# A graph and routing kernel: order of the first projections, where the edge weights' row factor is applied, and the routing chain

**Profiler page.** The page is one execution under the profiler, slowest core; times in us unless marked ns, Lnnn a source line. Parts: engine busy times, 40 slices in busy tenths (PEclk is TensorE's granted clock), DMA queues, the critical chain, the costliest instruction groups (busy, mean ns, idle before and its releaser), DMA issues.

```text
span 507.2 us, 9248 instructions
## 1 busy us (share of the span) xinstructions
PE 446.9 (88%) x2871; PEld 371.5 (73%) x2871; DVE 394.9 (78%) x830; ACT 296.3 (58%) x836; POOL 192.0 (38%) x157
## 2 busy tenths in 40 slices
PE   4189999999998999998889899799999946999992
PEld 1067888888877887986777777698987745788881
DVE  6859989999978886979999999678459774456652
ACT  0497566666662324975887778855335562466540
POOL 0188887788886887810000000000000008255321
PEclk9789999999999999999999999899999857999995
DMA  7980000000000000022000000000006964233210
GB/s 193 294 297 3 1 3 3 3 2 2 2 2 3 3 1 3 2 68 118 1 3 1 2 3 1 2 1 1 0 1 230 421 217 118 77 115 108 68 62 15
DMA packets 15778, 31.09 MB, mean 61 GB/s; under 512 B 7686, under 2 KB 8317, under 8 KB 14709
## 3 DMA queue, kind: packets, MB, share of 16 engines
q1 hardware_dynamic: 9237, 23.21, 13.6%
q0 software_dynamic: 6496, 7.31, 7.4%
HBM read 24.90 MB, written 7.38 MB: 64 GB/s over the span
## 4 chain that ended last, share of the span: by engine, by line
PE 48%; DVE 24%; ACT 10%; issue 8%; DMA 5%; SPq 3%; POOL 1%; DVEq 0%; POOLq 0%; ACTq 0%
PE banks L539 25%; DVE s_hot L1225 9%; PE banks L849 6%; ACT row_1h L1519 4%; PE banks L721 3%; DVE s_one L1209 3%; DMA rec<-in_x 3%; SPq L381 3%; PE banks L714 2%; PE banks L610 2%; PE banks L840 2%; DMA x_rows<-factors 1%; PE banks L573 1%; PE banks L702 1%; DVE stat L1296 1%
## 5 line engine op out<-in xcount | busy, mean ns | idle before, releaser
L461 POOL DMA_INDIRECT slots<-record,row_i x118 | 154.8, 1312 | 64.7 <-issue 64.7
L472 POOL DMA_INDIRECT rec<-x_rows,get_i x17 | 20.0, 1174 | 202.8 <-DMA x_rows<-factors 197.9
L702 PE MATMUL banks<-d_hot,s_hot 128*128 128x251 bf16 x648 | 80.2, 275 | 4.7 <-DVE s_hot L1225 4.4
L1575 ACT ACTIVATE adj<-banks x108 | 60.4, 585 | 22.2 <-PE banks L702 18.6
L702 PEld LDWEIGHTS banks<-d_hot,s_hot 128*128 128x128 bf16 x648 | 55.0, 97 | 15.1 <-issue 6.0
L539 PE MATMUL banks<-w_hi,xT_hi 128*125 128x512 f32 (+1 forms) x160 | 59.5, 372 | 0.8 <-DVE bia L1059 0.4
L539 PE MATMUL banks<-w_lo,xT_hi 128*125 128x512 f32 (+1 forms) x160 | 58.5, 366 | 0.0
L539 PE MATMUL banks<-w_hi,xT_lo 128*125 128x512 f32 (+1 forms) x160 | 58.5, 366 | 0.0
L1490 ACT ACTIVATE q_sb<-q_sb,hmax 125x64 f32<-125x64 f32 x80 | 26.7, 335 | 36.3 <-DVE hmax L1078 36.3
L1225 DVE TENSOR_TENSOR s_hot<-s_one,parts 128x1024 bf16<-128x1024 bf16 (+2 forms) x84 | 47.9, 623 | 0.0
L539 PEld LDWEIGHTS banks<-w_hi,xT_hi 128*125 128x125 f32 x160 | 29.7, 185 | 7.1 <-issue 1.6
(11 more groups left out here) (300 smaller groups left out, 1071.7 us busy)
## 6 DMA issues: line engine op xcount, KB each, us to landing
w_raw<-in_w2f SPq DMA_DIRECT2D x4, 1024.0 KB, 9.4
w_raw<-in_wqkv SPq DMA_DIRECT2D x3, 1024.0 KB, 18.9
rec<-in_x SPq DMA_DIRECT2D x2, 1120.0 KB
x_rows<-rec SPq DMA_DIRECT2D x10, 224.0 KB
w1a<-in_w1f SPq DMA_DIRECT2D x1, 2048.0 KB, 8.6
w1b<-in_w1f SPq DMA_DIRECT2D x1, 2048.0 KB, 16.5
b_sb<-in_b2f SPq DMA_DIRECT2D x1, 2048.0 KB, 22.9
slots<-record,row_i POOLq DMA_INDIRECT x118, 2.6
```

Of the source, the lines that this page charges most:

```text
L461: pool.indirect_dma_start(slots, bass.IndirectOffsetOnAxis(ap=row_i[:, c:c + 1], axis=0), record[:, c, :], None).then_inc(slot_st, 16)
L472: pool.indirect_dma_start(rec_c[:, c % RING, :], None, x1_rows, bass.IndirectOffsetOnAxis(ap=get_i[:, c:c + 1], axis=0)).then_inc(ld_rec[c ...
L702: mm = pe.matmul(flat_banks[:, bass.ds(at_in, AW)], s_hot[:, n % DB, i, q, :, j], d_hot[:, n % DB, q, :, j], start=False, stop=(i == WT - ...
L1575: act.activation(adj[:, bass.ds(w, BW2)], flat_banks[0:TP, bass.ds(out_at, BW2)], ACT.Copy).then_inc(win_ok, 1)
```

**Starting point.**

- time, median of 3 runs: 508.72 us (507.92 to 509.42)
- time of the profiled execution: 508.95 us
- its span: 507.2 us
- mean granted TensorE clock: 0.953
- TensorE matmul busy: 446.9 us (88%)
- VectorE busy: 394.9 us (78%)
- ScalarE busy: 296.3 us (58%)
- GpSimd busy: 192.0 us (38%)
- chain that ended last, by engine: TensorE 48%, VectorE 24%, ScalarE 10%, issue 8%, DMA 5%, SyncE's queue 3%

**Task.**

```python
xn = layernorm(x)
# graph branch
exp_e = exp(edge_weight - max(edge_weight, 0))
row_sum = segment_sum(exp_e, src)
atten_e = exp_e / (row_sum[src] + 1e-6)
Mfeat = xn @ Wm + bm
out0 = segment_sum(atten_e[:, None] * Mfeat[dst], src)
out1 = segment_sum(atten_e[:, None] * Mfeat[src], dst)
h = concatenate([out0, out1], -1) @ W1 + b1
h = relu(layernorm(h, gamma, beta))
h = relu(h @ W2 + b2)                     # zero where row_sum == 0
# linear attention branch
q, k, v = softmax(xn @ Wq.T + bq), softmax(xn @ Wk.T + bk), xn @ Wv.T + bv   # by head of 64
mix = ((q @ (k.T @ v)) / (q * k.sum(tokens)).sum(-1) + q) @ Wp.T + bp
x = x + h + mix
# routed experts: one of 8 for each node
xt = layernorm(x)
probs = softmax(xt @ Ws + bs); e = argmax(probs)
x = x + max(probs) * (gelu(xt @ W1[e] + b1[e]) @ W2[e] + b2[e])
```

**Modification.** Four parts. First projections: ScalarE loads the table for the square root ahead of its wait for x; the bias row of the fold is made first and the four fold products stand in four places, two of them between other TensorE work; the second node tile is normed and transposed later; VectorE finishes the first norm before it makes the first low part. Row factor: `adj` is left unscaled; the inward half of `msg` is multiplied by `rinv` instead (two tiles at a time), inward and outward products go to separate columns of a PSUM bank, and the outward one is scaled by `rinv` after its transpose, where the two are added (`comb`). Routing: the scan writes exclusive and inclusive ends in one array, a multiply and an add become one operation, the sum writes whole numbers directly, and the gather's indices are made before the scatter's. Order: the first high and low part of the second expert matrices are made ahead of the logits, and the first chunk's `up` runs before the second chunk's transpose. Left out below are the declarations of `hido`, `comb`, `ends` and the semaphores, and one memset of `ends`.

```diff
@@ -298,6 +301,10 @@
...
     return bank[3 + w][:, 0:WIN]
+
+def hid_to(w):
+
+    return bank[3 + w][:, 256:256 + WIN]
@@ -475,6 +483,7 @@
...
         gather(c)
+    pool.wait_ge(id_ok, 2)
@@ -509,18 +518,23 @@
...
     pe.wait_ge(ld_fold, 16)
-    for m in range(KD):
-        for k in range(2):
-            mm = pe.matmul(bank[(5, 7)[m // 2]][:, m % 2 * MD:(m % 2 + 1) * MD].rearrange("p (a n) -> p a n", a=2),
-                           wmt[:, k, m * 128:(m + 1) * 128], w1g[:, :, k, :],
-                           start=(k == 0 and m % 2 == 0), stop=(k == 1), skip_group_check=True)
-    mm.then_inc(fold_ps, 1)
...
     mm.then_inc(fold_ps, 1)
+
+    def fold_turn(m):
+        for k in range(2):
+            mm = pe.matmul(bank[(5, 7)[m // 2]][:, m % 2 * MD:(m % 2 + 1) * MD].rearrange("p (a n) -> p a n", a=2),
+                           wmt[:, k, m * 128:(m + 1) * 128], w1g[:, :, k, :],
+                           start=(k == 0 and m % 2 == 0), stop=(k == 1), skip_group_check=True)
+        if m % 2 == 1:
+            mm.then_inc(fold_ps, 1)
+
+    fold_turn(0)
+    fold_turn(1)
@@ -556,6 +570,9 @@
...
                             (w_hi[:, k, a:a + n], w_lo[:, k, a:a + n])) for k in range(KD)]).then_inc(done, 1)
+            if t == 0 and b == 3:
+                fold_turn(3)
+                x_turn(1)
@@ -575,8 +592,9 @@
...
     x_turn(0)
+    fold_turn(2)
     for t in range(NT):
-        if t + 1 < NT:
+        if 1 <= t < NT - 1:
@@ -718,15 +736,18 @@
...
         for w in range(NW):
-            pe.matmul(hid_at(w), msg[:, t, GH:MD], adjw[:, t, w, 0:WIN], start=(t == 0),
-                      stop=False, skip_group_check=True)
+            mm = pe.matmul(hid_at(w), msg[:, t, GH:MD], adjw[:, t, w, 0:WIN], start=(t == 0),
+                           stop=(t == NT - 1), skip_group_check=True)
+        if t == NT - 1:
+            mm.then_inc(in_ps, 1)
...
     for t in range(NT):
-        pe.wait_ge(even_ok if t % 2 == 0 else odd_ok, t // 2 + 1)
...
             adj_turn(t, part_)
+        if t % 2 == 0:
+            pe.wait_ge(in_ok, t // 2 + 1)
@@ -734,11 +755,13 @@
...
+        if w >= 1 and half_ == 0:
+            pe.wait_ge(hidi_ok, w)
...
             cols = slice(w * WIN, (w + 1) * WIN)
-            pe.matmul(hid_at(w), out_hi[:, j, :], adjT_hi[:, j, cols], start=False, stop=False, skip_group_check=True)
-            pe.matmul(hid_at(w), out_hi[:, j, :], adjT_lo[w][:, j, :], start=False, stop=False, skip_group_check=True)
-            mm = pe.matmul(hid_at(w), out_lo[:, j, 0:GH], adjT_hi[:, j, cols], start=False,
+            pe.matmul(hid_to(w), out_hi[:, j, :], adjT_hi[:, j, cols], start=False, stop=False, skip_group_check=True)
+            pe.matmul(hid_to(w), out_hi[:, j, :], adjT_lo[w][:, j, :], start=False, stop=False, skip_group_check=True)
+            mm = pe.matmul(hid_to(w), out_lo[:, j, 0:GH], adjT_hi[:, j, cols], start=False,
@@ -746,9 +769,10 @@
...
         if w >= 1:
-            pe.wait_ge(hn_ok, w)
+            pe.wait_ge(comb_ok, w)
         for i in range(2):
-            mm = pe.transpose(bank[0][0:TP, i * GH:(i + 1) * GH], hidc[:, w % 2, i * TP:(i + 1) * TP], ident)
+            pe.transpose(bank[0][0:TP, i * GH:(i + 1) * GH], hidc[:, w % 2, i * TP:(i + 1) * TP], ident)
+            mm = pe.transpose(bank[0][0:TP, (2 + i) * GH:(3 + i) * GH], hido[:, w % 2, i * TP:(i + 1) * TP], ident)
@@ -874,8 +898,8 @@
...
     xs_turn(0)
+    e = up(0)
     xs_turn(1)
-    e = up(0)
@@ -1043,10 +1067,12 @@
...
-    low_part(0)
+    dve.wait_ge(fold_ps, 1)
+    dve.tensor_copy(bias("m"), bank[4][0:TP, 0:MD]).then_inc(fold_ok, 1)
...
     dve.scalar_tensor_tensor(nmr[:, :], mv[:, :, 0], -1.0, rstd[:, :], ALU.mult, ALU.mult).then_inc(rstd_ok, 1)
+    low_part(0)
@@ -1055,8 +1081,6 @@
...
     low_part(1)
-    dve.wait_ge(fold_ps, 2)
-    dve.tensor_copy(bias("m"), bank[4][0:TP, 0:MD]).then_inc(fold_ok, 1)
@@ -1244,16 +1268,16 @@
...
-    def scale_adj(t):
-        a = adjw[:, t, :, 0:WIN]
-        dve.tensor_scalar(a, a, rinv[:, t:t + 1], None, ALU.mult).then_inc(odd_ok, 1)
-
-    scale_adj(1)
+    def scale_in(t):
+        a = msg[:, t:t + 2, GH:MD]
+        dve.tensor_tensor(a, a, rinv[:, t:t + 2].unsqueeze(2).to_broadcast([TP, 2, GH]), ALU.mult).then_inc(in_ok, 1)
+
+    scale_in(0)
...
     for t in range(NT):
-        if t % 2 == 0 and t + 3 < NT:
-            scale_adj(t + 3)
+        if t % 2 == 1 and t + 1 < NT:
+            scale_in(t + 1)
@@ -1265,7 +1289,15 @@
...
         for i in range(2):
-            last = dve.bn_stats(stat[:, 2 * w + i, :], bank[0][0:TP, i * GH:(i + 1) * GH])
+            t = 2 * w + i
+            last = dve.tensor_scalar(comb[:, w % 2, i, :], bank[0][0:TP, (2 + i) * GH:(3 + i) * GH], rinv[:, t:t + 1], None,
+                                     ALU.mult)
+        own_step(last)
+        dve.tensor_tensor(comb[:, w % 2, :, :], comb[:, w % 2, :, :],
+                          bank[0][0:TP, 0:2 * GH].rearrange("p (i n) -> p i n", i=2), ALU.add).then_inc(comb_ok, 1)
+        dve.wait_ge(comb_ok, w + 1)
+        for i in range(2):
+            last = dve.bn_stats(stat[:, 2 * w + i, :], comb[:, w % 2, i, :])
@@ -1278,7 +1310,7 @@
...
             t = 2 * w + i
-            last = dve.tensor_scalar(hid[:, w % 2, i, :], bank[0][0:TP, i * GH:(i + 1) * GH], mv[:, t, 0:1],
+            last = dve.tensor_scalar(hid[:, w % 2, i, :], comb[:, w % 2, i, :], mv[:, t, 0:1],
@@ -1310,6 +1342,12 @@
...
+    def w2_low(i):
+        dve.wait_ge(w2_hi_ok, i + 1)
+        dve.tensor_tensor(piece(w2_lo, i), piece(w2_raw, i), piece(w2_hi, i),
+                          ALU.subtract).then_inc(w2_lo_ok, 1)
+
+    w2_low(0)
@@ -1346,14 +1385,12 @@
...
     own_step(dve.tensor_copy(cnt[:, 0, :], cnt_i[:, 1, :]))
-    own_step(dve.tensor_tensor_scan(cnt[:, 1, :], cnt[:, 0, :], cnt[:, 2, :], 0.0, ALU.add, ALU.add))
-    own_step(dve.tensor_tensor(cnt[:, 3, :], cnt[:, 1, :], cnt[:, 0, :], ALU.subtract))
-    own_step(dve.tensor_scalar(cnt[:, 3, :], cnt[:, 3, :], float(CH), None, ALU.mult))
-    own_step(dve.tensor_tensor(eq[:, :, :], bank[7][0:TP, 0:NT * E].rearrange("p (t e) -> p t e", t=NT),
-                               cnt[:, 3:4, :].to_broadcast([TP, NT, E]), ALU.add))
+    own_step(dve.tensor_tensor_scan(ends[:, 1:E + 1], cnt[:, 0, :], cnt[:, 2, :], 0.0, ALU.add, ALU.add))
+    own_step(dve.scalar_tensor_tensor(eq[:, :, :], ends[:, 0:E].unsqueeze(1).to_broadcast([TP, NT, E]), float(CH),
+                                      bank[7][0:TP, 0:NT * E].rearrange("p (t e) -> p t e", t=NT), ALU.mult, ALU.add))
     own_step(dve.tensor_tensor(eq[:, :, :], eq[:, :, :], oh[:, :, :], ALU.mult))
-    own_step(dve.tensor_reduce(best[:, :], eq[:, :, :], X, ALU.add))
-    own_step(dve.tensor_copy(pos_i[:, :], best[:, :]))
+    with nc.allow_low_precision(reason="whole numbers below NC * CH, one of them not zero"):
+        own_step(dve.tensor_reduce(pos_i[:, :], eq[:, :, :], X, ALU.add))
@@ -1368,14 +1405,14 @@
...
-    own_step(dve.tensor_tensor(own[:, :, :], cnt[0:1, 1:2, :].to_broadcast([1, NC, E]),
+    own_step(dve.tensor_tensor(own[:, :, :], ends[0:1, 1:E + 1].unsqueeze(1).to_broadcast([1, NC, E]),
...
     own_step(dve.tensor_scalar(idf[:, :], bank[6][:, 0:NC], -1.0, float(PADID), ALU.mult, ALU.add))
-    dve.tensor_copy(out_i[:, :], idf[:, :])
     dve.tensor_scalar(get_i[:, :], idf[:, :], float(N - 1), None, ALU.min).then_inc(id_ok, 1)
+    dve.tensor_copy(out_i[:, :], idf[:, :]).then_inc(id_ok, 1)
@@ -1401,10 +1438,8 @@
...
-    for i in range(4):
-        dve.wait_ge(w2_hi_ok, i + 1)
-        dve.tensor_tensor(piece(w2_lo, i), piece(w2_raw, i), piece(w2_hi, i),
-                          ALU.subtract).then_inc(w2_lo_ok, 1)
+    for i in range(1, 4):
+        w2_low(i)
@@ -1423,19 +1458,20 @@
...
+    act.activation(std[:, 0:1], const("eps")[0:TP, :], ACT.Sqrt).then_inc(sum_ok, 1)
...
     last.then_inc(sum_ok, 1)
-    act.wait_ge(sum_ok, 1)
+    act.wait_ge(sum_ok, 2)
...
     act.activation(x_sum[:, 1, :], x_sum[:, 0, :], ACT.Copy, scale=-1.0 / D).then_inc(sum_ok, 1)
-    act.wait_ge(sum_ok, 2)
+    act.wait_ge(sum_ok, 3)
...
     last.then_inc(sum_ok, 1)
-    act.wait_ge(sum_ok, 3)
+    act.wait_ge(sum_ok, 4)
@@ -1444,8 +1480,6 @@
...
     high_part(0)
-    act.activation(std[:, 0:1], const("eps")[0:TP, :], ACT.Sqrt).then_inc(sum_ok, 1)
-    act.wait_ge(sum_ok, 4)
@@ -1457,7 +1491,6 @@
...
     norm(0)
-    norm(1)
@@ -1475,9 +1508,10 @@
...
     high_part(1)
+    norm(1)
     high_part(2)
-    act.wait_ge(fold_ps, 1)
     for i in range(2):
+        act.wait_ge(fold_ps, i + 2)
@@ -1576,10 +1610,6 @@
...
-    def scale_adj(t):
-        a = adjw[:, t, :, 0:WIN]
-        act.activation(a, a, ACT.Copy, scale=rinv[:, t:t + 1]).then_inc(even_ok, 1)
@@ -1588,22 +1618,24 @@
...
-    act.wait_ge(rinv_ok, 1)
-    scale_adj(0)
-    scale_adj(2)
     for t in range(NT):
-        if t % 2 == 1 and t + 3 < NT:
-            scale_adj(t + 3)
...
+    def hid_in(w):
+        if w >= 2:
```

(25 more changed lines are left out.)

**Predicted.** No single bound was assumed where the change acts; each part was priced by the wait that ended last. The terms -2.1 - 3.9 + 5.4 - 1.3 gave -1.9 us, so 506.8 us, range 503.3 to 509.8.

**After the run.** New time over old: 0.9919, so faster.

The changed kernel took 503.97 us (median of 15 runs) against 508.49 us for the kernel before (15 runs). The ratio is 0.9919, 95% interval 0.9897 to 0.9941: 4.1 us less (3.0 to 5.2), within the stated range and about twice the 1.9 us of the forecast. Apart from one disturbed run, single runs of the changed kernel lie between 500.9 and 506.7 us; the profiled one took 506.7 us (span 504.8), the longest but for the disturbed one, so its trace holds more than 2 us above the median.

A forecast was written before the change was run, and what follows sets the result against it.

The forecast's parts named there:

- First projections: Until the v product, ScalarE and VectorE feed TensorE; v and all after it were put 2.1 us earlier.
- The first step: At the first projections, table load off the path, one norm and transpose moved: v product 2.1 us earlier than 41.68 us.
- the step that carries the saving to the end: After the v product, all that follows was also put 2.1 us earlier.
- Row factor at the transposes: Transposes start as soon as the table is complete; idle time, clock and one scaling wait together gain 3.9 us.
- The idle time: Before the first transposes, about 2.2 of TensorE's 2.97 us idle were row sums, reciprocal and scaling, expected to go.
- the scaling waits: At the eighth tile, one wait for a scaling was expected to give 0.5 us.
- the clock: At the first transposes, a lower clock after the idle time, of which 1.2 us was expected back.
- Row factor behind it: Extra VectorE work per window, TensorE's wait for the first norm and six more transposes give back 5.4 us.
- The price of one window: On VectorE, two scalings (0.73 us) and an add (about 0.4), 1.2 us for each window from the third on.
- Routing: Before the gather, the shorter chain is worth nothing, since the gather waits for the 6.56 us store of the factors.
- Experts: At the experts' start, the first up product no longer waits for the second transpose of 1.11 us: 1.3 us gained.

**Why the kernel became 4.1 us faster, and why the forecast of 1.9 us was too small.**

The cause of the 4.1 us (3.0 to 5.2) is the unscaled table, which lets the transposes start earlier and at full clock, and the new order at the start of the experts. With the row factor moved and nothing else changed, the kernel took 2.2 us less (0.9 to 3.5); with the routing steps and the order at the experts' start alone 1.6 us less (0.2 to 3.0); with the new order of the first projections alone 0.1 us more (1.2 less to 1.4 more). The three add up to 3.7 us, with about 1.3 us of uncertainty in each. Eight kernels were profiled, one execution each: the one before, the changed one, these three, the changed one with the old order of the first projections, and the one before and the changed one with the last six of GpSimd's scatters left out (750 edges then miss in the table). The old and the new of each part are compared over these eight.

**First projections: forecast 2.1 us to the end, measured none alone.** The first step held: the v product began 2.6 us earlier in the changed kernel, and in the three profiled kernels with the new order TensorE reached the sort at 197.6 to 198.6 us, in the five with the old one at 198.8 to 202.4. What failed is the step that carries the saving to the end. GpSimd issues 118 scatters of edge records, one after another, mostly 1.19 us each and 0.30 between, and the table needs them all. In the kernel before, the last scatter ended at 220.4 us and VectorE waited for the sort until 226.5; the load of the records, issued at 221.9, takes 2.5 us, so it was there at 224.4 and hid with only 2.1 us to spare. With the new order the last scatter ended at 223.3 us (alone) and 223.9 us (whole change), 2.9 and 3.5 us later though the first one began only 0.5 later, and VectorE waited 2.6 and 4.35 us for the load. Leaving the last six scatters out of the changed kernel let the table start at 223.75 us and took another 1.8 us off its median, though the intervals of the two ratios overlap; in the kernel before the same cut gave a ratio of 0.9989 (0.9969 to 1.0009). So the first part has worth only as far as the scatters keep up. Shown are the missing gain of the new order alone and the two waits; that the scatters took the gain in the median too is argued, because both profiled runs with the waits were long ones (509.2 us against a median of 507.8, and 506.7 against 504.0).

Part of the scatters' delay is visible. A scatter that begins just after a long VectorE operation lasts until after its end. GpSimd and then VectorE in the changed kernel:

```profile
97.24 1.19 POOL L469 DMA_INDIRECT slots<-record,row_i  x1 [0.30 <-issue]
98.73 3.05 POOL L469 DMA_INDIRECT slots<-record,row_i  x1 [0.30 <-issue]
```

```profile
98.54 2.24 DVE L976 TENSOR_TENSOR_SCAN run<-run,hot 125x1000 int16<-125x1000 int16 x1
```

The scan runs from 98.54 to 100.78 us and the scatter ends at 101.78, one scatter's 1.0 us behind it. The same is seen at 29.0 us, where a subtraction of 2.29 us stretches a scatter to 2.61 us; in the kernel before the same subtraction stretched one to 2.21 us. Scatters over 2.4 us: one before, four after; the busy time of all 118 is 154.8 and 157.8 us, and the 3.0 us between them is the delay, once the 0.5 of the start is taken off the 3.5. The Trainium skill, GPSIMD Engine Reference, section Specifications, says that GpSimd shares its SBUF interfaces with VectorE and contends with instructions that have two SBUF inputs; the scan and the subtraction are such, so the trace agrees. Whether the new order makes such meetings more likely is open. In the six profiles with all the scatters the last one ended at 219.3 to 220.6 us with the old order and at 223.3 and 223.9 with the new one. But with six fewer it ended at 212.2 us with the old order and 211.0 with the new, and in the kernel before the same scatter, the 112th, had ended at 209.1: the old order, too, has executions 3 us late. Over all eight profiles a late series goes with an early sort: where the 112th scatter ended at 211.0 to 212.6 us TensorE reached the sort at 197.6 to 198.8, and where it ended at 207.7 to 209.3 at 199.9 to 202.4. The order of the first projections alone does not explain that, since one kernel of the first group has the old order.

**Row factor at the transposes: forecast 3.9 us gained, measured 4.3.** From the row sums to the first outward product took 36.5 us in the kernel before and in both others with the old factor and all the scatters (37.9 in the one with six fewer, with a granted clock of 0.68 from 320 to 330 us), and 32.1 in all four with the new one. The idle time, the scaling waits and the clock all came back: the first ten transposes took 1.33 us instead of 2.03. The Trainium skill, TensorE: Matmul & The Clock Gate, section What's actually happening, has an idle array fall to 1.2 GHz and a busy one run at 2.4; the trace agrees: the granted clock (TensorE's mean clock as a share of full speed) of the ten microseconds from 320 us was 0.83 with 2.97 us idle ahead of the transposes and 1.00 with 0.92.

**Row factor behind it: forecast 5.4 us given back, measured 6.3 up to the logits and 4.1 up to the gather.** The price of one window was near: two scalings 0.61 and an add 0.43 us, 1.04 where 1.2 was put down. In the profiled pair the last logits product came 52.7 us after the first outward product instead of 46.4, 6.3 more. Missed was that the kernel before had slack behind it. SyncE's queue of 20 row stores took 23.3 us, from 387.6 to 410.9, and the store of the factors stood behind it; the gather began 58.2 to 58.4 us after the first outward product in all four kernels with the old factor, although the last logits came 46.4 to 48.2 us after it. GpSimd's first gather, in the kernel before and in the changed one:

```profile
418.26 2.78 POOL L472 DMA_INDIRECT rec<-x_rows,get_i  x1 [197.88 <-DMA x_rows<-factors]
```

```profile
419.86 2.28 POOL L480 DMA_INDIRECT rec<-x_rows,get_i  x1 [195.96 <-DVE out_i L1415]
```

The routing steps between the last logits and the gather take 10.2 us where the old, longer chain sets the gather, so the slack before was 1.6 us (58.2 - 46.4 - 10.2). The pair's 6.3 us less this slack and less 0.7 us of shorter routing steps make 4.0, and the gather came 62.3 us after the outward product, 4.1 later than before. With the factor alone the last logits came at 54.2 us and the gather at 64.4, so 6.2 were given back, more than was gained. So the sum of the profiled stretches of the factor alone, 4.3 gained and 6.2 lost, contradicts its median, which is 2.2 us faster; that profiled run was the longest of its twelve and had both first up products of the experts mostly at the lower clock (3.2 and 3.4 us instead of 1.99). The clocks of the single runs point to the clock: its five runs up to 506.0 us had a mean granted clock of 0.962 to 0.967, the seven longer ones 0.950 to 0.960, and this one 0.950. In the changed kernel with the old order of the first projections it is the same, five runs up to 504.3 us at 0.963 to 0.968 and seven longer ones at 0.956 to 0.960. In which stretch the shorter runs save their time is not shown, and stays open.

**Routing: forecast nothing, because the store of the factors hides it.** That is right for the old factor, where the store releases the gather in every profile, also with the shorter chain. With the new factor the routing steps release it in every profile, and the shorter chain counts: from the last logits product to the gather 10.2 us with the long one and 9.5 to 9.6 with the short one, an effect of 0.7 us. A term priced at nothing because it was hidden was uncovered by another part of the same change.

**Experts: forecast 1.3 us, measured about 2.7.** From the first gather to the first chunk's down product took 17.0, 17.1, 17.1 and 15.7 us in the four kernels with the old order at the experts' start, and 14.1, 14.4, 13.7 and 14.2 in the four with the new one. The forecast took the wait for the second transpose alone. TensorE in the kernel before:

```profile
424.72 0.64 PE L840 MATMUL banks<-cst,xs 128*128 128x128 f32 x4 [2.73 <-ACT xs L1672]
426.55 1.11 PE L840 MATMUL banks<-cst,xs 128*128 128x128 f32 x4 [1.19 <-ACT xs L1672]
427.86 2.07 PE L849 MATMUL banks<-w1a,xsT 128*128 x4 [0.19 <-issue]
429.73 1.91 PE L849 MATMUL banks<-w1b,xsT 128*128 x4
```

The filling products, matmuls whose results nobody reads, had ended at 422.0 us, TensorE idled for 2.73 and 1.19 us, and the first up product took 3.79 us at a granted clock of 0.52 (425 to 430 us). In the changed kernel they end as the first transpose begins, at 425.8, the clock is 1.00 and the product takes 1.99 us. In this pair that is 1.8 us (3.79 - 1.99) of the 2.9 (17.0 - 14.1); about 1.1 are left for the order itself, near the 1.3 of the forecast.

The profiled pair, 507.2 and 504.8 us of span, adds up so: the row sums 1.85 us later, from there to the first outward product 4.34 shorter, from there to the gather 4.09 longer, from the gather to the first down product 2.94 shorter, and the last down product at full clock (1.67 us instead of 2.72) 1.05 shorter: -2.4. The last of these is no effect of the change. The last down product in the chain of the kernel before and of the changed one:

```profile
496.61 2.72 PE banks L539 x6
```

```profile
495.29 1.67 PE banks L553 x6
```

It took 1.65 to 1.67 us in the seven other profiled kernels, old order or new, and 2.72 only in this execution of the kernel before. The median gained 1.7 us more than this pair, 2.8 without that chance gain. Two candidates for the difference are on record, and neither is shown: the late scatters of the profiled run, whose removal went with 1.8 us of the median, and the clock, which in this run was 0.956, the lowest of the changed kernel's undisturbed runs (0.956 to 0.966; the run of 503.97 us had 0.956 too).

So the direction was right, the size was not, and the errors went both ways: 2.1 us too much for the first projections, and too little for the transposes (0.4), for the way to the gather with its slack and its shorter routing steps (1.3 in the profiled pair) and for the experts (1.4). The forecast of the time is nearer to the measurement than its terms are, by the luck that these errors partly cancel.

**What to carry to other kernels.**

Before a saved microsecond is carried to the end, look at every other series that the next stage waits for, and by how much it was hidden: here 118 scatters had 2 us to spare, the next stage waited 2.6 and 4.35 us for them in the two profiles with the new order and all the scatters, and the new order alone gained nothing in the median. One profiled execution can be 3 us off in such a series, so compare several before an order is blamed. In the same way a cost can fall into slack: a serial queue of stores that sets the next stage pays for part of what is added beside it, and uncovers the steps that it hid. Filling products are worth placing so that they last until the real work comes: where they ended 2.73 us early, the first up product took 3.79 us instead of 1.99.

**What the runs showed of the hardware.**

- A GpSimd scatter of 125 records, 1.19 us by itself, took 3.05 us when a VectorE scan of 2.24 us had begun 0.19 us before it; another took 2.61 us beside a subtraction of 2.29 us.
- 20 stores of node rows (224 and 26 KB in turn) kept SyncE's queue for 23.3 us while the weights of the experts were loaded, about 1.2 us each (23.3 / 20), and so, with the old row factor, set the start of the gather.
- The up product of eight matmuls took 1.99 us at a granted clock of 1.00 and 3.79 us where the clock was about 0.5, after idle times of 2.73 and 1.19 us.
